# The last pair's stores shared by two queues, and half of the last column sums on GpSimd, in an eight-core wavelet-attention kernel

## What was changed

The last pair's sums go to a tensor of their own, `last_ring`, so that L939 waits for no store. The last pair's four stores are issued by two queues: two by ScalarE, between its copies of `mode_dft` number 4 and number 5, and two by SP; each queue has a semaphore. The difference of each slice in `last_columns` moves from VectorE to GpSimd, which waits for `s_last` (the slice's `add_attention`) as VectorE's sum does; TensorE waits for both.

```diff
+        last_ring = sb("last_ring", [PART, PART])
...
+        def store_last(queue, parts):
+            _, band, j = place_of(PAIRS - 1)
+            queue.wait_ge(s_outc, STEPS)
+            for part in parts:
+                dst = fine_out[band][j][CHUNK * part:CHUNK * (part + 1)].rearrange("s q c -> q s c")
+                queue.dma_start(dst, lines(last_ring[QUARTER * part:QUARTER * (part + 1), :])).then_inc(s_laststore[parts[0] // 2], 16)
...  # load_attention, SP
-                sp.wait_ge(s_store[p % 2], stored(p))
+                if p == PAIRS - 1:
+                    for half in range(2):
+                        sp.wait_ge(s_laststore[half], 32)
+                else:
+                    sp.wait_ge(s_store[p % 2], stored(p))
...  # SP
-                store_pair(p)
+                if p == PAIRS - 1:
+                    store_last(sp, (2, 3))
+                else:
+                    store_pair(p)
...  # GpSimd, after its last unit
+            pool.wait_ge(s_fres, 2)
+            pool.wait_ge(s_lowres, 32)
+            for k in range(PIECES):
+                chans = slice(CH // PIECES * k, CH // PIECES * (k + 1))
+                pool.wait_ge(s_last, k + 1)
+                low_and_high = [lines(res_fine[:, m])[:, :, chans] for m in range(2)]
+                nc.gpsimd.tensor_tensor(columns[:, 1, :, chans], *low_and_high, ALU.subtract).then_inc(s_lodiff, 1)
...  # VectorE, last_columns
-                for dj, op in enumerate((ALU.add, ALU.subtract)):
-                    last = nc.vector.tensor_tensor(columns[:, dj, :, chans], lines(res_fine[:, 0])[:, :, chans], lines(res_fine[:, 1])[:, :, chans], op)
-                last.then_inc(s_lohi, 1)
+                low_and_high = [lines(res_fine[:, m])[:, :, chans] for m in range(2)]
+                nc.vector.tensor_tensor(columns[:, 0, :, chans], *low_and_high, ALU.add).then_inc(s_lohi, 1)
...  # VectorE, last unit
-            dve.wait_ge(s_store[(PAIRS - 1) % 2], stored(PAIRS - 3))
-            nc.vector.tensor_tensor(out_ring[:, (PAIRS - 1) % 2, 0:PART], head_pairs[:, 0:PART], head_pairs[:, PART:2 * PART], ALU.add).then_inc(s_outc, 1)
+            nc.vector.tensor_tensor(last_ring[:, :], head_pairs[:, 0:PART], head_pairs[:, PART:2 * PART], ALU.add).then_inc(s_outc, 1)
...  # ScalarE
             copy_attended(STEPS - 1)
-            for g in range(HEAD_GROUPS + 2, GROUPS):
+            copy_mode_dft(HEAD_GROUPS + 2)
+            store_last(act, (0, 1))
+            for g in range(HEAD_GROUPS + 3, GROUPS):
                 copy_mode_dft(g)
...  # TensorE, before each slice
                 pe.wait_ge(s_lohi, k + 1)
+                pe.wait_ge(s_lodiff, k + 1)
```

More of the change, by code:

```diff
@@ L402, in half_image @@
         s_lohi = sem("s_lohi")
+        s_lodiff = sem("s_lodiff")
+        s_laststore = [sem(f"s_laststore{half}") for half in range(2)]
         s_conv = sem("s_conv")
```

## The program it belongs to

```
# L0: two levels of a 2x2 wavelet split
for _ in range(2):
    w = dwt2(cur); hps.append(w[..., C:]); cur = w[..., :C]
cur = cur + 0.25 * axial_mhsa(cur, lp)               # 4 heads of 32, column attention, then row attention
for l in (1, 0):
    mixed = einsum('gd,bhwdc->bhwgc', mix[l], hps[l])  # three bands mixed
    att = axial_mhsa(mixed, hp)
    cur = idwt2(concat([cur, hps[l] + gain[l] * att]))  # sums and differences of the four bands
# L1: along the 128 rows: trend = moving average of 25;
#     out = trend + irfft( rfft(x - trend)[:64] @ (w_real + i*w_imag) )
```

## The kernel as it stood

| what | value |
|---|---|
| time, median of 3 runs | 288.81 us (287.72 to 288.82) |
| span of the profiled execution, core 6 | 284.7 us |
| median time less that span | 4.1 us |
| spans of the 8 cores | 279.4 to 284.7 us |
| busy share: TensorE, VectorE, ScalarE, GpSimd | 89%, 78%, 66%, 49% |

### Profiler output for the unedited kernel

One profiled execution on the slowest core, in us unless ns is written; L12 is line 12 of the kernel. 1 busy time (PEld: TensorE's weight loads), 2 busy tenths in 40 slices (PEclk: granted clock), 3 DMA queues, 4 the chain that ended last, 5 costly groups with the idle time before them and its releaser, 6 DMA issues.

```text
span 284.7 us, 14304 instructions; the slowest of 8 cores (279.4 to 284.7 us)
## 1 busy us (share of the span) xinstructions
PE 253.9 (89%) x6072; PEld 212.3 (75%) x6072; DVE 223.4 (78%) x428; ACT 187.9 (66%) x358; POOL 138.6 (49%) x226
## 2 busy tenths in 40 slices
PE   0897779999999999999899999999989999998983
PEld 0786668777687877877787777888778878877872
DVE  2799999999798979765687778567857989994674
ACT  2844687788967687656657777866568777856121
POOL 5273546565634664456246427465646656525000
PEclk9999999999999999999999999999999999999998
DMA  6970000730101010110011222212221422232214
GB/s 146 216 137 2 5 2 5 141 51 15 17 12 24 14 22 12 20 21 15 12 24 37 44 42 39 51 39 50 41 51 33 83 36 30 41 66 34 43 25 148
DMA packets 36970, 13.13 MB, mean 46 GB/s; under 512 B 32075, under 2 KB 34635, under 8 KB 36908
## 3 DMA queue, kind: packets, MB, share of 16 engines
q1 hardware_dynamic: 36908, 12.22, 22.5%
HBM read 6.71 MB, written 4.19 MB: 38 GB/s over the span
## 4 chain that ended last, share of the span: by engine, by line
PE 73%; DVE 9%; issue 5%; SPq 4%; DMA 4%; ACT 3%; POOL 1%; ACTq 0%; DVEq 0%; POOLq 0%
PE ps_out L1323 18%; PE ps_pair L1230 17%; PE ps_score L1259 14%; PE ps_pair L1305 11%; PE ps_score L1276 10%; PE ps_pair L1214 3%; DMA x_rows<-in_x 3%; SPq L517 2%; DVE mixed_fine L699 1%; DVE row_sums L877 1%; ACT prob L1062 1%; DVE high L691 1%; DVE prob L772 1%; DMA x_rows<-fine_out 1%; SPq L444 1%
## 5 line engine op out<-in xcount | busy, mean ns | idle before, releaser
L1323 PE MATMUL ps_out<-w_out,u_t 128*128 128x132 f32 x384 | 63.4, 289 | 1.5 <-ACT u_t L962 0.8
L962 ACT ACTIVATE prob_t<-ps_score 128x1024 f32<-128x1024 f32 (+1 forms) x48 | 44.0, 916 | 28.4 <-PE ps_score L1276 28.3
L770 DVE TENSOR_REDUCE row_max<-ps_score 128x8 f32<-128x512 f32 x72 | 49.3, 685 | 16.5 <-PE ps_score L1259 16.2
L1230 PE MATMUL ps_pair<-z_t,w_score 128*128 128x128 f32 x384 | 56.4, 290 | 1.9 <-issue 1.2
L1259 PEld LDWEIGHTS ps_score<-z_t,q_t 32*64 32x64 f32 x3072 | 39.3, 130 | 21.1 <-issue 20.3
L1323 PEld LDWEIGHTS ps_out<-w_out,u_t 128*128 128x128 f32 x384 | 50.3, 190 | 5.6 <-issue 1.4
L1230 PEld LDWEIGHTS ps_pair<-z_t,w_score 128*128 128x128 f32 x384 | 47.4, 194 | 6.1 <-issue 2.8
L772 DVE TENSOR_TENSOR prob<-ps_score,row_max 128x512 f32<-128x512 f32 x72 | 49.8, 692 | 2.5
L1259 PE MATMUL ps_score<-z_t,q_t 32*64 32x64 f32 (+1 forms) x3072 | 45.8, 229 | 5.0 <-issue 2.1
L1062 ACT ACTIVATE prob<-prob 128x1024 f32<-128x1024 f32 (+1 forms) x48 | 45.0, 937 | 0.9 <-DVE prob L772 0.8
L962 ACT ACTIVATE u_t<-ps_pair 128x512 f32<-128x512 f32 x48 | 28.6, 597 | 21.9 <-PE ps_pair L1305 21.7
(11 more groups left out here) (106 smaller groups left out, 282.8 us busy)
## 6 DMA issues: line engine op xcount, KB each, us to landing
x_rows<-in_x SPq DMA_DIRECT2D x8, 256.0 KB, 7.0
fine<-out_ring SPq DMA_DIRECT2D x48, 32.0 KB, 2.0
x_in<-fine SPq DMA_DIRECT2D x24, 64.0 KB, 3.0
out<-row_diffs SPq DMA_DIRECT2D x4, 256.0 KB, 3.0
fine_out<-out_ring SPq DMA_DIRECT2D x48, 16.0 KB, 1.7
x_rows<-fine_out SPq DMA_DIRECT2D x12, 64.0 KB, 2.7
coarse_rows<-low SPq DMA_DIRECT2D x4, 128.0 KB
x_rows<-high SPq DMA_DIRECT2D x2, 256.0 KB, 5.1
```

What stands on the lines that cost most here:

```text
L770: nc.vector.tensor_reduce(most[:, slots], src[:, slots], AX.X, ALU.max).then_inc(s_max, 1)
L962: copy = lambda out, src, scale=1.0: nc.scalar.activation(out, src, ACT.Copy, scale=scale)
L1230: last = mm(out, w_score[:, g.weights, head], tokens, start=True, stop=True)
L1323: last = mm(ps_out[:, head // 2, HEAD_OUT * (head % 2):HEAD_OUT * (head % 2 + 1)], u_t[:, u % 2, PART * head:PART * (head + 1)], w_out[:, ...
```

## Timing with the edit

Run time stayed within half a per cent, down by 0.41%.

The changed kernel took 286.93 us in the median of 20 runs (285.68 to 288.58), the kernel before 288.59 us in 20 runs. The ratio is 0.9959, with a 95% interval of 0.994 to 0.9978: 0.41% less, or 1.2 us (0.6 to 1.7). Forecast were 1.35 us and 287.5 us.

The account below looks back on a forecast made before the run. Bound: SP's issues before the last load, then VectorE's 6.17 us last stage. Savings of 0.94 + 0.31 + 0.1 = 1.35 us take 288.8 to 287.5 us, 0.47% less; range 286.8 to 289.0.

Parts of the forecast that it names:

- The wait in front of the last sum, worth nothing: VectorE's 1.71 us wait at L939 for pair 29's stores: removing it by itself gains nothing, only cover for later work.
- Two stores to ScalarE, -0.94: Last pair: SP issues two stores fewer before its last load, 2 x 0.47, so VectorE's last stage starts 0.94 us sooner.
- T0: Start of VectorE's slice 0 in the last stage, at 273.53 before; forecast to move to 272.59.
- the 1.19: ScalarE's idle 1.19 us before copy 5, waiting for TensorE; claimed to hold its two issues, 0.47 each, at no cost.
- The slices, -0.31: Last stage: GpSimd takes each slice's difference; port collisions leave 0.31 us, not 1.1; TensorE's last quarter starts 5.91 after T0.
- the 0.28 and 0.59 after a release: Last stage: a blocked VectorE instruction of 0.42 ends 0.28 us after GpSimd's; a blocked GpSimd sum 0.59 after VectorE's.
- The result's stores, -0.1: Kernel end: store 1 of the result leaves 0.9 us sooner; 0.1 us saved, between 0 and 0.4.
- The 4.1 us around the span unchanged: Run time outside the 284.7 us span: 4.1 us, assumed the same after the change.
- No collision: Rival, last stage: VectorE and GpSimd don't block each other; slices save 0.72, not 0.31; 287.05 us; chance 0.10.
- GpSimd first: Rival, last stage: GpSimd gets the port first in each slice; last quarter 1.18 us later, 288.95 us, no gain; chance 0.12.
- Slow on short runs: Rival, last stage: GpSimd pays for runs of 8 channels; at 1.13 us per difference 289.24 us, slower; chance 0.08.
- ScalarE's stores late: Rival, last pair: one of ScalarE's stores lands after SP's; only 0.41 us stays, 288.4 us; chance 0.10.

Follow-up runs that it names:

- ring alone: Kernel before, with only the last pair's sums in their own buffer, all four stores on SP and both column operations on VectorE: ratio 1.0012.
- stores alone: Changed kernel with both column operations back on VectorE, so only the buffer and the split stores remain: ratio 0.9974 to the kernel before.
- no-read kernel: Changed kernel with a GpSimd memset in place of its difference, left out of the result: 284.02 and 286.94 us, not compared.
- two slices: Changed kernel with GpSimd's differences in slices 0 and 1 alone, the others on VectorE: ratio 0.9965.
- difference alone: Kernel before, with only the differences of all slices moved to GpSimd: ratio 0.9985.
- with GpSimd first: Changed kernel, with VectorE's sum of each slice waiting for GpSimd's difference: ratio 1.0052.
- the first comparison: Changed kernel against the kernel before, 20 runs each: 286.93 and 288.59 us, ratio 0.9959.
- the second: Changed kernel, unaltered, compared again with the kernel before: ratio 1.0003 (0.9975 to 1.0031).

## Looking back

### Why the prediction was right

The time lies in the range, 0.6 us under the predicted one and 0.13 above its lower end, and the ratio's 0.41% beside the 0.47% forecast. That the total came so near is partly luck: the phases give less, as the last paragraph of this section says. The mechanism of both main terms held. By steps:

- **The wait in front of the last sum, worth nothing: right**, shown by the ring alone (1.0012).
- **Two stores to ScalarE, -0.94: right in mechanism, 0 to 0.17 too large.** SP's last store moves up by 1.05 us, but the landing of the last store is 0.1 to 0.2 us slower (1.56 to 1.79 and 1.66) and the load 0.03 to 0.05. T0 came 0.77 and 0.94 us sooner after the last scaled heads, and 0.94 in the stores alone. The issue by ScalarE, for which no row existed, costs 0.36 and 0.45 us and fits into the 1.19. The Trainium skill's rule that a second issuer saves only the issuing time (DMA: Bandwidth & Descriptors, Issuing engines are not separate DMA queues) agrees with these traces: nothing of the landing was saved.
- **The slices, -0.31: right to 0.02.** The last quarter came at T0 + 5.92 (5.91 said), slice 1 at 277.59 (T0 + 1.52 said and measured), slice 3's attention sum ended at T0 + 4.77 (4.79). The 0.42 us of a single sum, which the prediction read off, stands there for the attention sum only; it measured 0.42 too. Order of the starts, the 0.28 and 0.59 after a release, and GpSimd's slipping in between two queued VectorE instructions are as read from the earlier trace rows. The no-read kernel shows that it is GpSimd's reading and not its writing that has to wait, which the rows alone didn't.
- **The result's stores, -0.1: missed.** The end phase is 3.13 and 3.36 against 3.00. Stores do leave further apart, yet the phase varies by 0.6 us from profile to profile (2.85 to 3.45), so neither my 0.1 nor a loss is shown.
- **"The 4.1 us around the span unchanged": missed, by 0.2.** The time of a run less the span of its slowest core is 1.73 to 1.90 us in the 35 runs of the kernel before in one comparison, 1.74 to 1.89 in the stores alone, and 1.82 in the mean with two slices. In the changed kernel it is 1.79 to 2.52, mean 2.00, again 2.04, and 2.06 in the difference alone. It comes with GpSimd's differences in all four slices on VectorE's heels; with GpSimd first it is 1.86. No row shows the cause. Most of my 4.1 was simply the distance of one execution from the median.
- **The rivals.** No collision: out (0.83, and the no-read kernel). GpSimd first: did not happen on any slice of any core (VectorE's sums took 0.42 or 0.43 us). Slow on short runs: out, 0.72 alone. ScalarE's stores late: out, they land before SP's on every core.

The sum of the phases gives 0.9 us, the 0.2 outside the span leaves about 0.7; the first comparison says 1.2 (0.6 to 1.7), the second 0 (-0.9 to 0.7). That is one result, seen through a comparison that scatters by 0.3%.

### What to carry to other kernels

Where a chain runs through a queue that only issues, count its issues in front of the last load: SP spent 0.47 us on each here, and an engine that idles next to it can take them for nothing, as long as its own gap (here 1.19 and 3.04 us) is longer. Before work is split between VectorE and GpSimd, look for what stands beside it: beside a VectorE instruction that has one operand in PSUM the half on GpSimd was free, in the two slices without such a sum it cost 0.35 us more than it saved, and offloading half brought the last bank sooner than offloading all. For effects under 0.3% trust phases cut at the same marks on all cores before the total.

### What the runs showed of the hardware

- A VectorE instruction with two SBUF inputs and a GpSimd one that reads SBUF exclude each other (VectorE's 0.42 us became 0.83, GpSimd's 0.72 became 0.87 to 0.98), and a waiting GpSimd instruction gets in ahead of the next queued VectorE one. A GpSimd memset to the same places is not held up: 0.31 us each time. The Trainium skill (SBUF — State Buffer, Who interferes with whom) says that such a VectorE instruction contends with GpSimd's reads and not with one that only writes; these traces agree: the difference ended 0.59 us behind VectorE's sum, the memset before its end.
- TensorE's granted clock fell at the end of the kernel with GpSimd first: 1.00 up to 282, 0.78 in the next microsecond, then 0.50, the lower level of 1.2 GHz, after 1.2, 1.2 and 0.6 us of idle time in front of its last three groups. The two halves of the last quarter took 1.03 and 1.07 us instead of 0.73 and 0.66, which is 0.7 us of that kernel's loss. In the changed kernel, whose waits there are 0.15 to 0.31 us, the clock stays at 1.00.
- An issue that usually takes 0.43 us took 1.0 to 2.4 us once near the end on nearly every core, on SP before and on ScalarE too once it issued more (1.28 to 1.66 us on six of eight cores, in both profiles). In the no-read kernel, where the result's stores follow one another sooner, an issue of them took 0.73 to 1.60 us on all eight cores. Why isn't shown.
